# Moving adjacency loads behind the deviations and spreading node sums over group 0

## What was changed

GpSimd does the deviations of quarters 0 and 1 without a load between them, issues one load of group 0 behind quarter 1 and one behind quarter 2, and the other six behind `rsc`. TensorE spreads the maximum right after `cols(2)`; the first eight node sums, which stood ahead of it, are now done with the next eight in one piece ahead of row 1. Nodes 16 to 31, of which eight stood behind row 1 and eight behind chunks 1 to 4, are now spread over all of chunks 1 to 7: three behind chunks 1 and 2, two behind chunks 3 to 7.

```diff
--- before.py
+++ after.py
@@ -68,7 +68,7 @@
 HB = NJ // XH
 NT = 3
 KACT = 3
-SUMS = (8, 16, 24)
+SUMS = (0, 16, 19, 22, 24, 26, 28, 30, 32)
 LATE = (NJ - NT * NB) // 4
 BIG = 2.0 ** 90
 
@@ -303,11 +303,15 @@
                 e_step(p.tensor_scalar(d, d, 1.0, 0.0, ALU.mult, ALU.min))
 
             early = NT * NB
-            for q in range(XQ):
-                x_deviations(q)
-                load_adj(0, (2 * q, 2 * q + 1))
+            x_deviations(0)
+            x_deviations(1)
+            load_adj(0, (0,))
+            x_deviations(2)
+            load_adj(0, (1,))
+            x_deviations(3)
             pool.wait_ge(x_devs, XQ)
             p.tensor_scalar(rsc[:, :], rs[:, :], SC, 0.0, ALU.mult, ALU.add).then_inc(rsc_made, 1)
+            load_adj(0, range(2, NCH))
             pool.wait_ge(less_max, 1)
             pool.wait_ge(si_made, 2)
             e_args(0, early)
@@ -820,10 +824,6 @@
             row(0)
             pe.wait_ge(ht_by_dve, 2)
             cols(2)
-            pe.wait_ge(hc_made, 2)
-            pe.wait_ge(x_devs, 1)
-            sum_hn(0, SUMS[0])
-
             pe.wait_ge(smax_made, 1)
             mm(aux[2][:, 0:P], ones[:, :], tt[:, 0:P], start=True, stop=True,
                skip_group_check=True).then_inc(smax_spread, 1)
@@ -835,7 +835,6 @@
             sum_hn(SUMS[0], SUMS[1])
             pe.wait_ge(s_turned_made, 2)
             row(1)
-            sum_hn(SUMS[1], SUMS[2])
 
             def chunk(g, c, t):
                 o = (c % 2) * CH
@@ -900,8 +899,7 @@
             row(2)
             for c in range(1, NCH):
                 chunk(0, c, c)
-                if c <= 4:
-                    sum_hn(SUMS[2] + 2 * (c - 1), SUMS[2] + 2 * c)
+                sum_hn(SUMS[c], SUMS[c + 1])
             pe.wait_ge(w_here, 48)
             with pe.Fori(1, NG) as g:
                 for c in range(NCH):
```

## What the kernel has to compute

```python
def gat(x, adj, W, a):
    h = x @ W.T
    e = leaky_relu((h @ a[:128])[:, None] + (h @ a[128:])[None, :], 0.2)
    att = softmax(where(adj > 0, e, -9e15), axis=1)
    return att @ h

h = maximum(layernorm(x), 0.0)
x = x + gat(h, adj, L0_W, L0_a)
h = maximum(layernorm(x), 0.0)
x = x + relu((adj * adj @ h) @ L1_W + L1_b)
```

## The kernel as it stood

| | |
|---|---|
| time, median of 3 runs | 405.6 us (405.08 to 405.66) |
| the profiled execution | 406.04 us, its span 404.1 us |
| TensorE matmul busy | 387.0 us, 96% |
| VectorE busy | 223.5 us, 55% |
| ScalarE busy | 199.7 us, 49% |
| GpSimd busy | 74.5 us, 18% |
| chain that ended last | PE 79%, ACT 12%, DVE 4%, POOL 2% |

### One profiled run, no edit

How to read it: one execution, slowest core, us unless ns; L and a number is a source line. 1 busy time by engine, 2 the same in 40 slices (tenths; PEclk the granted TensorE clock), 3 DMA queues, 4 the chain that set the end, 5 groups by cost and what they waited for, 6 DMA issues and landing times.

```text
span 404.1 us, 9898 instructions
## 1 busy us (share of the span) xinstructions
PE 387.0 (96%) x4006; PEld 317.3 (79%) x4006; DVE 223.5 (55%) x724; ACT 199.7 (49%) x424; POOL 74.5 (18%) x141
## 2 busy tenths in 40 slices
PE   2899999999999999999999999999999999999997
PEld 2788888998998999999999999998544554554586
DVE  5867898996776776776775776675310310110112
ACT  3779997666665665665765765861020000000000
POOL 3953200037050060020131130010062100000000
PEclk9999999999999999999999999999999999999999
DMA  7999999003999959503759757000089994000000
GB/s 234 93 108 107 109 108 106 2 4 108 121 108 107 106 48 106 53 0 27 65 48 95 60 47 74 0 0 0 2 78 106 115 136 62 26 0 28 27 28 28
DMA packets 15128, 27.07 MB, mean 67 GB/s; under 512 B 1920, under 2 KB 2816, under 8 KB 14976
## 3 DMA queue, kind: packets, MB, share of 16 engines
q0 software_dynamic: 11792, 22.30, 54.5%
q1 hardware_dynamic: 3024, 4.39, 3.2%
q10 hardware_dynamic: 288, 0.07, 0.1%
HBM read 87.56 MB, written 2.11 MB: 222 GB/s over the span
## 4 chain that ended last, share of the span: by engine, by line
PE 79%; ACT 12%; DVE 4%; POOL 2%; issue 1%; DMA 1%; DVEq 0%; SPq 0%
PE aux L936 27%; PE acc L858 22%; PE acc L862 12%; PE acc L860 11%; ACT key L378 6%; ACT XAB L410 5%; PE acc L921 2%; PE aux L895 2%; DVE pos L597 1%; DVE neg L604 1%; DMA x<-x_dram 1%; PE aux L774 1%; PE aux L889 1%; POOL rs L264 1%; ACT u L384 1%
## 5 line engine op out<-in xcount | busy, mean ns | idle before, releaser
L858 PE MATMUL acc<-XAB,pos 128*128 128x258 f16 x1008 | 229.6, 273 | 4.0 <-DVE neg L604 4.0
L862 PE MATMUL acc<-XAB,neg 128*128 128x129 f16 x1008 | 224.7, 223 | 0.0
L860 PE MATMUL acc<-XAB,neg 128*128 128x129 f16 x1008 | 221.5, 220 | 0.0
L378 ACT ACTIVATE key<-s_now,bsj 128x512 fp8e4<-128x512 f32 x192 | 122.7, 709 | 23.9 <-DVE neg L604 22.6
L862 PEld LDWEIGHTS acc<-XAB,neg 128*128 128x128 fp8e4 x1008 | 98.4, 98 | 12.5
L858 PEld LDWEIGHTS acc<-XAB,pos 128*128 128x128 fp8e4 x1008 | 100.7, 100 | 6.0 <-issue 3.6
L860 PEld LDWEIGHTS acc<-XAB,neg 128*128 128x128 fp8e4 x1008 | 97.6, 97 | 0.2
L936 PE MATMUL aux<-M,h 128*128 128x512 fp8e4 x384 | 84.2, 379 | 0.0
L597 DVE TENSOR_TENSOR pos<-M,key 128x512 uint32<-128x512 uint32 x64 | 44.3, 692 | 54.4 <-PE acc L862 40.6
L936 PEld LDWEIGHTS aux<-M,h 128*128 128x128 f16 x384 | 37.6, 98 | 43.5
L755 DVE TENSOR_TENSOR tt<-acc,b 128x128 f32<-128x128 f32 x32 | 7.3, 284 | 90.6 <-PE acc L921 90.6
(11 more groups left out here) (100 smaller groups left out, 268.3 us busy)
## 6 DMA issues: line engine op xcount, KB each, us to landing
M<-adj_dram POOLq DMA_DIRECT2D x64, 256.0 KB, 11.0
XAB<-adj_dram POOLq DMA_DIRECT2D x16, 256.0 KB, 19.0
x<-x_dram SPq DMA_DIRECT2D x8, 256.0 KB, 5.0
out_dram<-x SPq DMA_DIRECT2D x7, 256.0 KB, 2.0
s_row<-s_dram POOLq DMA_DIRECT2D x1, 1280.0 KB, 6.9
out_dram<-x SPq DMA_DIRECT2D x1, 128.0 KB, 1.8
out_dram<-x SPq DMA_DIRECT2D x2, 64.0 KB, 1.7
w<-w_dram ACTq DMA_DIRECT2D x1, 64.0 KB, 4.7
```

Source lines behind the costliest of these rows:

```text
L378: last = a(key[:, o + k * IG:o + (k + 1) * IG].bitcast(F8), s_now[:, :], ACT.Relu, bias=bsj[:, j:j + 1], scale=BIG, saturate=False)
L858: mm(acc[b][:, 0:2 * W], dp, XA[:, j, :, :].rearrange("p k w -> p (k w)"), start=first, stop=end, skip_group_check=True)
L860: mm(acc[b][:, 2 * W:3 * W], dn, XB[:, j, 0, :], start=False, stop=False, skip_group_check=True)
L862: last = mm(acc[b][:, 2 * W:3 * W], dn, XB[:, j, 1, :], start=False, stop=end, skip_group_check=True)
```

## A guess before measuring

Bound: waits on ScalarE and VectorE through group 0, TensorE from group 1. The 3.0 us gained are given back before group 1's second chunk, sum 0.0; 0.4 us on top for slow sums gives 406.0 us, range 404.6 to 408.2.

## Timing with the edit

The edit hardly moved the run time (+0.3%).

The changed kernel takes 407.06 us (median of 20 runs, 405.71 to 407.79) against 405.65 us before (20 runs, 405.08 to 406.31): 1.003 times the time, 95% interval 1.0022 to 1.0039, or 1.4 us slower. The runs of the changed kernel spread over 2.1 us, those of the kernel before over 1.2 us. The spread has an order. In 8 of the 20 runs the mean granted clock of TensorE was 1.0, and their median is 406.24 us; in the other 12 it was 0.983 to 0.996, and their median is 407.3 us. (The mean is taken over the whole span; 0.996 is what 3.4 us at half clock leave.)

What follows compares the result with a forecast made beforehand.

Steps and rivals of the forecast that it cites:

- slower the likeliest by a little: Whole kernel: chances given as slower 0.40, within 0.2% 0.38, faster 0.22.
- ScalarE's exponentials Fs start 3.0 us earlier: Before group 0: Fs right behind ScalarE's keys, at 22.4 instead of 25.39 us, 3.0 us gained and carried through group 0.
- forecast 2.3 for the centring: Before group 0: with fewer loads between deviations, the last centring comes about 2.3 us earlier.
- forecast 1.9: Before group 0: VectorE's last scores come about 1.9 us earlier, so ScalarE's first keys start at 20.5 instead of 22.39 us.
- The loads come in time although they are issued later: Group 0: its later loads still land well ahead of their chunks; no cost.
- The last two sums, behind chunk 7, give the gain back: End of group 0: VectorE waits for them; second chunk of group 1 starts at 69.05 us against 69.06.
- forecast 0.5 + 0.1 + 2.65 us: After chunk 7: two sums 0.5 us, hand-over 0.1, VectorE's copy of lone to the gather freeing the first bank 2.65.
- The sum of these is 0.0: Up to the second chunk of group 1: the 3.0 us gained are given back, sum 0.0 us.
- 0.4 us on top: Ahead of row 1: sixteen sums and the first chunk may run at the slow rate and push TensorE late, 0.4 us.
- TensorE idles 2.7 us before group 1 and may run at half rate afterwards: 408 us: Before group 1: the slow-side case, some 2.7 us idle, then perhaps half rate, 408 us; no chance of its own.

Runs made afterwards that it cites:

- a second series: The changed kernel run again without any further change, 10 runs: 407.24 us, 1.0038 of the kernel before.

## Afterwards

### Why the prediction was partly right

The prediction was 406.0 us, 404.6 to 408.2, with slower the likeliest by a little; the time was 407.06 us. The main cause of the measured outcome is the place of the last two node sums. They stand behind chunk 7 of group 0, and VectorE waits for them (4.18 us) before it splits and gathers for group 1. That gives back the whole gain of the preamble (the work before group 0) and leaves TensorE idle for 2.83 us; in one profile the granted clock then read 0.51 for 3.4 us, and 12 of 20 runs show a mean clock of 0.983 to 0.996. With these sums moved ahead of chunk 7 and all else as changed, the kernel took 403.53 us against 405.55 us before.

- *With fewer loads between the deviations and no sums ahead of the maximum, ScalarE's exponentials Fs start 3.0 us earlier, and group 0 keeps that.* Right as a mechanism, measured 2.7 us, and 2.8 us at the end of the last split of group 0. The last `nm`, for which the last centring waits, came 2.2 us earlier (forecast 2.3 for the centring), ScalarE's first keys 1.6 us (forecast 1.9), and Fs follows the keys without a gap, since the maximum is ready before they end. The 0.3 us that are missing lie in the keys' start: VectorE's twenty scores now run without a wait, one every 0.21 us, so they and no longer the loads set that moment.
- *The loads come in time although they are issued later.* Right: VectorE's one wait in group 0 that the profile after puts down to a load is 0.38 us, ahead of the split of chunk 7, and the waits at the same step of the chunks before it are as long and put down to no load.
- *The last two sums, behind chunk 7, give the gain back.* Right: forecast 0.5 + 0.1 + 2.65 us less the 0.25 us that TensorE waited there before, 3.0 us in all. From the start of chunk 7 of group 0 to the second chunk of group 1 it takes 7.68 us before and 10.74 us after, so 3.1 us. With the last two sums moved behind chunk 7 in the kernel before, and nothing else, the time rose from 405.55 to 409.07 us in a run at full clock.
- *The sum of these is 0.0, and 0.4 us on top, as sixteen sums at a slow rate push TensorE late.* At full clock this comes to +0.4 us, and the runs of the changed kernel at full clock have a median of 406.24 us, +0.6 us; in the profile the second chunk of group 1 starts 0.5 us later. The total is nearly right, but partly by luck, as two sizes were off and nearly cancel: the gain was forecast 0.3 us too large, and the slow sums, forecast at 0.4 us, cost 0.2 us in this profile. There sixteen nodes took 6.22 us, 0.39 us each, where eight later ones took 1.95 us before, 0.24 us each; TensorE started chunk 1 of group 0 1.07 us after its split had ended (33.18 against 32.11 us) and worked without idling until it was 0.26 us behind at chunk 7, against 0.06 us before. In two further profiles with the same work up to there the sixteen took 5.44 and 5.84 us, and TensorE was 0.06 and 0.07 us behind at chunk 7, as before the change: there the slow sums cost nothing.
- *TensorE idles 2.7 us before group 1 and may run at half rate afterwards: 408 us.* This is the step that failed, by its weight. The gap was forecast right (2.83 us), but the fall of the clock stood there as a case outside the sum; it is the usual case, 12 of 20 runs and 8 of 10 in a second series, counted by a mean clock of 0.996 or less. Its price was 1.6 us in a profile and 1.1 us between the medians of the runs at a mean clock of 1.0 and of the others, less than the 2 us that 408 meant. Over all runs it adds 0.6 x 1.1 = 0.7 us, which is most of the 1.06 us that the forecast lacks. With the gap filled by matmuls that nobody reads, and VectorE's wait unchanged, the kernel took 405.74 us instead of 407.24 us.

That idleness brings the clock down to 1.2 GHz and activity brings it back to 2.4 GHz is also what the Trainium skill, "TensorE: Matmul & The Clock Gate", section "What's actually happening", states. The trace agrees: after 2.83 us of idleness the granted clock was 0.51 from 66.06 to 69.48 us, and 1.00 again after TensorE had worked through that stretch. The same section says that the monitor's window runs freely and isn't restarted by a kernel. No run here shows that by itself; that 20 of 30 runs have a lowered mean clock and 10 have not is in keeping with it.

What was only argued: that the fall stands behind this gap in every run with a lowered mean clock. It was seen there in one profile of the changed kernel and in one of the kernel before with the late sums; a mean of 0.983, as one run has, takes more than one such stretch, and with the gap filled two runs of 0.987 lost no time. Why the two groups of runs lie 1.1 us apart, where the one profile lost 1.6 us, stays open too.

### What to carry to other kernels

Work that is moved out of the way on the critical engine has a reader somewhere: look up which wait its last piece ends, and what that engine would otherwise have done ahead of time. Here the sums of two nodes, 0.5 us of matmuls, behind the last chunk cost 3.5 us, as VectorE could no longer prepare the next group under that chunk. When a change opens an idle gap of some 3 us on TensorE, price the gap and the slow stretch behind it, and look at the granted clock of every run: one profile may show the luckier kind.

### What the runs showed of the hardware

After a gap of 2.83 us on TensorE the clock fell to half in the two profiles that caught it, for 3.4 us each time, and by the mean clock in two runs of three of the changed kernel (20 of 30). In these two profiles it fell 1.1 and 0.6 us after work had begun again, not in the gap. In the profiles of the kernels with a gap of 0.25 or 0.38 us near the same place the clock stayed at 1.00 there.

The column of the granted clock doesn't show the slow start of a kernel. Stretches of TensorE in the kernel before, then the node sums with the shortest, median and longest matmul in ns:

```profile
20.00:22.00 2.00, 2.00 (x10) 1.00 1.06 107
22.00:24.00 2.00, 2.00 (x12) 1.00 1.06 107
...
29.00:35.00 6.00, 6.00 (x69) 1.00 1.06 106
```

```profile
L774 PE MATMUL aux<-M,rs x64: 275/275/561, 20.8 to 52.9; 128*128 128x128 f32 x64
```

The clock reads 1.00 in every stretch, yet the same matmul takes up to 561 ns in the first of them and 275 ns later; the first eight nodes took 3.72 us, the next eight 1.95 us. The records of the clock in that trace begin only at 24.36 us, at the end of the first eight, and the column reads 1.00 where there is no record. In the profile of the changed kernel they begin at 26.27 us, 5.2 us after the start of the sixteen sums, which took 6.22 us. In three further profiles with the same sums they begin 4.4, 3.8 and 3.6 us after it, and the sums took 5.84, 5.53 and 5.44 us: what lies ahead of that moment runs slowly. The Trainium skill, "TensorE: Matmul & The Clock Gate", section "Seeing it yourself", warns that the clock events in traces have been seen to be unreliable. Here they agree with the durations, and only the column ahead of the first of them misleads; there the durations are the better witness.
